# Expert biases as one rounded product over stacked halves of the routing weights, in an adaLN attention and mixture-of-experts block

## The chip, the cores and the metric

The kernel runs on one core of one Trainium2 chip. The metric is the device time of one execution in microseconds (us), the median of three runs. Its engines are TensorE (PE, with weight loads as PEld), VectorE (DVE), ScalarE (ACT), GpSimd (POOL) and SyncE (SP), which issues most DMAs. TensorE's clock has two levels, 1.2 and 2.4 GHz; the profile shows the granted share of the upper one.

## What is computed

One transformer block over 8 batches of 256 tokens with 128 features (2048 tokens, 16 tiles of 128): adaptive layer norm, attention with 16 heads of 8, a residual, a second adaptive layer norm, and a feed-forward part with a shared expert and 8 routed ones, two per token. Cut to what matters here:

```
scores = softmax(xt @ gate_w.T);  idx = top_k(scores + gate_b, 2)
cw = sum_k one_hot(idx_k) * scores[idx_k]                # [token, expert], two entries a token not zero
a  = swiglu((xt @ w1[e].T + b1[e]) * (xt @ w3[e].T + b3[e]))
y  = a @ w2[e].T + b2[e]
routed = sum_e cw[:, e] * y[e];   shared = the same with weight 1
x = x + gb * (routed + shared)
```

The change concerns the term sum_e cw[t, e] * b2[e, d], a product of the weights with the 8 expert biases b2.

## The kernel before

**Attention** runs as a pipeline over the 8 batches (`bodies`): in body b, 16 slots i issue the scores of batch b+1, the exponentials and values of batch b and the projections of batch b+2. Which step stands in which slot is an order written out by hand in constants at the top (lines 50 to 80). The last body (b = 7) also holds the second norm, the gate and the routing of the first three chunks: `top(0, k)` and, in slot 15, `expert_weights(0)` on DVE (line 1077).

**The expert layers** run over NC = 4 chunks c of CW = 512 tokens and in each over NX = 9 experts n (0 is the shared one), k = 9c + n in all. One expert has two half steps, u = 2n for its g part and 2n + 1 for its l part; half step numbers run through the kernel, 18 for each chunk. In a half step TensorE makes two products of 128x512, each from three rounded (fp32r) ones (`product`, lines 1172 to 1174). ACT copies one result with its bias (line 751 for g, 759 for l), DVE multiplies the other with it (1090, 1098) and clamps (1093, 1101), ACT takes the sigmoid (784), POOL weights X by the routing weight (543), DVE multiplies (1138, `weighted`), POOL once more (552, `gate`), and TensorE adds the expert's second layer to bank 6 (`second_layer`, 1449), three experts behind. Three pairs of PSUM banks go round, so TensorE's half step u waits for DVE's u - 3.

**The order around the change.** `beside(half_step)` on each engine inserts the rest of the work by hand: constants ending in `_BY` say behind which half step. On DVE, an even half step's insert comes right behind the clamp of line 1093, on TensorE behind the half step's products, on ACT behind the copy and the previous sigmoid (even) or behind line 759 (odd). All engines take their instructions in order.

**The routing weights.** `cw` is [token, chunk tile, expert] in SBUF. `cwT_chunk(c)` (line 1350) transposes a chunk's four tiles on TensorE into a PSUM bank, 8 rows by 512 tokens, in half steps 1, 1, 17 and 50 for chunks 0 to 3. `cwT_out(c)` (676) copies them on ACT, in the same half steps, to `cwT`, which lies over the attention's output OT. From there they have two uses. SP writes them to DRAM (`weights_out`, 399) and reads each expert's row back over all partitions into `cwB`, a ring of three (414), for POOL's line 543. And `second_layer(c, 0)` starts the sum in bank 6 with b2 times cwT, fp32, 8 rows deep (line 1444): the bias term.

```
pe.wait_ge(cwT_done, c + 1)
pe.matmul(bank[Y_BANK][:], b2[:], cwT[:, c * CW:(c + 1) * CW], start=True, stop=False)
```

This comes in chunk c beside expert 3. SP's queue at the start issues its input loads in a row (lines 358 to 373), the expert weights w13 as the last but one (372). POOL's queue begins with memsets (434 to 439), then masks, and splits w13 into two fp32r halves, expert by expert (443, 445).

Of the kernel before, what the change touches and what calls it, by code (L numbers as in the profile page):

```python
# [25 lines left out]
def block_kernel(nc, x_d, w4_d, cT_d, wmod_d, w13_d, w2_d, b13_d, b2_d, sb2_d, gw_d, gb_d, ident_d, cols_d, rev_d, y_d):  # L26
# [47 lines left out]
    CWT_BY, CWT_OUT_BY = (1, 1, 17, 50), (1, 1, 17, 50)  # L74
# [12 lines left out]
    with ctx:  # L87
# [59 lines left out]
        b2 = sb("b2", [NE, D])  # L147
# [18 lines left out]
        cwT = OT[0:NE].rearrange("p a g s -> p (a g s)")  # L166
# [100 lines left out]
        cwT_mm = sem("cwT_mm")  # L267
        cwT_done = sem("cwT_done")
# [87 lines left out]
        def _(sp):  # L356
# [9 lines left out]
            sp.dma_start(b2[:], b2_d).then_inc(small_in, DMA)  # L366
# [32 lines left out]
            def weights_out(c):  # L399
                sp.wait_ge(cwT_done, c + 1)  # L400
                sp.dma_start(cwd[:, c * CW:(c + 1) * CW], cwT[:, c * CW:(c + 1) * CW]).then_inc(cw_out[c], DMA)
# [5 lines left out]
            def chunk(c):  # L407
# [10 lines left out]
                if 0 < c < EARLY:  # L418
                    weights_out(c + 1)

            weights_out(0)
            weights_out(1)
# [10 lines left out]
        def _(pool):  # L433
# [73 lines left out]
            def body(b, par):  # L507
# [63 lines left out]
        def _(act):  # L571
# [104 lines left out]
            def cwT_out(c):  # L676
                act.wait_ge(cwT_mm, c + 1)
                act.wait_ge(otr_mm, TB * (NB - 1 if c < 2 else NB))
                act.activation(cwT[:, c * CW:(c + 1) * CW], bank[CWT_BANK[c]][0:NE, :], ACT.Identity)\
                 .then_inc(cwT_done, 1)  # L680
# [58 lines left out]
            act.wait_ge(small_in, 6 * DMA)  # L739
# [63 lines left out]
        def _(dve):  # L803
# [120 lines left out]
            def guards(step):  # L924
# [16 lines left out]
                if step == 4:  # L941
                    dve.wait_ge(g_chain, 5)
                    dve.wait_ge(small_in, 6 * DMA)
# [162 lines left out]
            def beside(half_step):  # L1106
# [62 lines left out]
        def _(pe):  # L1169
# [117 lines left out]
            def attendedT(b, par, qt):  # L1287
# [5 lines left out]
                if isinstance(b, int) and b == NB - 1:  # L1293
                    pe.wait_ge(cwT_done, 2)
# [6 lines left out]
            def concatT(b):  # L1301
# [36 lines left out]
            def gate(t):  # L1338
                c, k = t // CT, t % CT
                if t == 0:  # L1340
                    pe.wait_ge(stage_ready, 4 * NB)
                    pe.wait_ge(small_in, 6 * DMA)
# [7 lines left out]
            def cwT_chunk(c):  # L1350
                pe.wait_ge(cw_done, 1 if c < EARLY else 2)
                if c == 0:
                    pe.wait_ge(rt_ready, NB - 1)
                if c == 2:
# [3 lines left out]
                for k in range(CT):  # L1358
                    last = pe.transpose(bank[CWT_BANK[c]][0:NE, k * P:(k + 1) * P], cw[:, c * CT + k, :], ident[:])
# [77 lines left out]
            def second_layer(c, n):  # L1437
                if n == 0:
# [5 lines left out]
                    pe.matmul(bank[Y_BANK][:], b2[:], cwT[:, c * CW:(c + 1) * CW], start=True, stop=False)  # L1444
# [51 lines left out]
            pe.wait_ge(small_in, 6 * DMA)  # L1496
# [58 lines left out]
```

## Time and profile before

| | us |
|---|---|
| Time of three runs | 337.85, 337.9, 338.98 (median 337.9) |
| The profiled execution: its own time | 337.2 |
| Its span, first to last instruction | 335.4 |
| Busy: PE, PEld, DVE, ACT, POOL | 304.9, 222.0, 281.7, 215.1, 206.3 |
| Mean granted clock of TensorE | 0.987 |
| The expert layers, from their first product of line 1172 to the end | 182 to 335 |

Busy times overlap, since the engines run side by side. A row of the timeline has the start in us from the span's start, the duration in us, engine, line, operation, output and inputs, shape and count, and in brackets the idle time before it with the line that ended it; idle times under about 0.15 us are not shown. Matmuls are pipelined, so recorded durations overlap and the pitch from start to start is what a product costs in a stream. A fp32 product is recorded twice, an fp32r product once.

### The profile page before, as it was taken

How to read it: one execution, taken by the hardware profiler on the slowest of the kernel's cores; microseconds unless marked ns; L12 is line 12 of the kernel's file. 1: busy time of each engine (PE TensorE's matmuls, PEld its weight loads, DVE VectorE, ACT ScalarE, POOL GpSimd, SP SyncE). 2: the span in 40 equal slices, each digit the busy share in tenths (PEclk: the TensorE clock that was granted, in tenths of full speed). 3: DMA queues.
4: the chain of work that ended last, by engine and by line, in shares of the span. 5: the costliest groups of instructions: out<-in, count | busy, mean ns of one | idle time of the engine just before them, and what ended most of it. 6: DMA issues, size and time to landing. Idle time of an engine off the chain costs nothing.

```text
span 335.4 us, 6309 instructions
## 1 busy us (share of the span) xinstructions
PE 304.9 (91%) x1884; PEld 222.0 (66%) x1884; DVE 281.7 (84%) x563; ACT 215.1 (64%) x403; POOL 206.3 (62%) x295
## 2 busy tenths in 40 slices
PE   1777898989999899999999999999999997999983
PEld 1645776767777677766676867766767674766751
DVE  6789787888888788888836799999689999999994
ACT  4535878787878889785765744555467664555451
POOL 2174657473755857378683366658977555766681
PEclk9969999999999999999999999999999999999999
DMA  6820000100000000000000222121122111231210
GB/s 184 292 92 3 5 2 5 64 4 5 4 2 5 2 2 2 0 4 4 2 4 0 88 74 65 37 90 56 50 85 66 60 64 47 75 71 63 71 56 31
DMA packets 9579, 15.39 MB, mean 46 GB/s; under 512 B 3112, under 2 KB 3888, under 8 KB 9424
## 3 DMA queue, kind: packets, MB, share of 16 engines
q1 hardware_dynamic: 9408, 14.80, 14.1%
q8 instruction: 13, 0.21, 0.3%
q10 hardware_dynamic: 144, 0.26, 0.3%
q14 instruction: 14, 0.11, 0.2%
HBM read 13.67 MB, written 1.12 MB: 44 GB/s over the span
## 4 chain that ended last, share of the span: by engine, by line
PE 55%; DVE 22%; issue 9%; POOL 7%; ACT 4%; DMA 1%; DVEq 0%; ACTq 0%; POOLq 0%
PE bank L1266 8%; PE bank L1172 8%; PE bank L1238 8%; PE bank L1174 7%; PE bank L1173 7%; PE bank L1250 5%; DVE M L886 5%; PE bank L1449 4%; DVE F L1138 3%; DVE F L1090 3%; DVE F L1098 3%; POOL F L543 2%; DVE F L1093 2%; POOL F L552 2%; PE bank L1298 2%
## 5 line engine op out<-in xcount | busy, mean ns | idle before, releaser
L886 DVE TENSOR_REDUCE M<-bank 128x2 f32<-128x512 f32 x128 | 85.7, 683 | 19.9 <-PE bank L1238 19.1
L635 ACT ACTIVATE F<-bank 128x512 f32<-128x512 f32 x128 | 73.5, 598 | 10.5 <-PE bank L1250 8.8
L552 POOL TENSOR_TENSOR F<-F 128x512 f32<-128x512 f32 x35 | 45.8, 1308 | 52.3 <-DVE F L1138 41.1
L1238 PE MATMUL bank<-Kx,Qst 128*128 128x512 f32 x128 | 59.4, 468 | 7.0 <-DVE M L886 6.7
L751 ACT ACTIVATE F<-bank,b 128x512 f32<-128x512 f32 x36 | 24.8, 689 | 52.9 <-PE bank L1174 52.9
L1250 PE MATMUL bank<-Qst,Kx 128*128 128x256 f32 x256 | 51.8, 285 | 0.0
L1250 PEld LDWEIGHTS bank<-Qst,Kx 128*128 128x128 f32 x256 | 46.9, 189 | 5.7 <-ACT F L635 0.6
L543 POOL TENSOR_TENSOR F<-F,cwB 128x512 f32<-128x512 f32 x32 | 47.2, 1475 | 0.4 <-DVE F L1093 0.4
L462 POOL TENSOR_SCALAR Kx<-stage,cols 128x256 fp32r<-128x256 f32 x96 | 45.0, 486 | 0.0
L459 POOL TENSOR_TENSOR Qst<-stage,zcol 128x256 fp32r<-128x256 f32 x24 | 14.7, 611 | 43.8 <-DVE stage L869 43.8
L1449 PE MATMUL bank<-F,w 128*128 128x512 f32 x72 | 37.3, 601 | 2.7 <-POOL F L552 2.5
L1266 PE MATMUL bank<-F,Vb 128*32 128x256 f32 x512 | 34.3, 385 | 2.9 <-ACT F L635 2.9
L1238 PEld LDWEIGHTS bank<-Kx,Qst 128*128 128x128 f32 x128 | 25.0, 195 | 16.9 <-DVE M L886 11.4
L1172 PE MATMUL bank<-Kx,w13h 128*128 128x512 f32 x72 | 34.4, 477 | 0.9 <-DVE F L1098 0.9
L618 ACT ACTIVATE hiS<-bank,cols 128x512 fp32r<-128x512 f32 x32 | 23.4, 732 | 17.8 <-PE bank L1174 15.8
L1172 PE MATMUL bank<-stage,w13h 128*128 128x512 f32 x72 | 33.6, 466 | 0.2 <-DVE F L1098 0.2
L1101 DVE TENSOR_SCALAR F<-F 128x512 f32<-128x512 f32 x36 | 31.4, 873 | 1.2
L759 ACT ACTIVATE F<-bank,b 128x512 f32<-128x512 f32 x36 | 24.7, 686 | 6.8 <-PE bank L1174 6.6
L1090 DVE SCALAR_TENSOR_TENSOR F<-bank,b,F 128x512 f32<-128x512 f32 x36 | 26.6, 740 | 2.6 <-ACT F L751 2.5
L1138 DVE SCALAR_TENSOR_TENSOR F<-F 128x512 f32<-128x512 f32 x36 | 25.5, 708 | 3.9 <-POOL F L543 3.8
L1174 PE MATMUL bank<-Kx,w13h 128*128 128x512 f32 x72 | 28.4, 394 | 0.0
L1174 PE MATMUL bank<-stage,w13h 128*128 128x512 f32 x72 | 28.3, 393 | 0.0
(147 smaller groups left out, 621.6 us busy)
## 6 DMA issues: line engine op xcount, KB each, us to landing
cwB<-cw_scratch SPq DMA_DIRECT2D x32, 256.0 KB, 3.2
F<-in_w SPq DMA_DIRECT2D x1, 2304.0 KB, 10.0
Qst<-mhl SPq DMA_DIRECT2D x64, 4.0 KB
xs<-in_x SPq DMA_DIRECT2D x3, 256.0 KB, 4.3
out_y<-ga_b SPq DMA_DIRECT2D x3, 256.0 KB, 3.5
w<-in_w SPq DMA_DIRECT2D x1, 576.0 KB, 10.9
ga_b<-ga_scratch SPq DMA_DIRECT2D x1, 512.0 KB, 4.0
xs<-in_x ACTq DMA_DIRECT2D x1, 256.0 KB, 4.2
```

Source lines behind the costliest of these rows:

```text
L462: last = pool.tensor_scalar(Kx[:, par, J * g + j, :], stage[:, 1, g, :].bitcast(fp32), cols[:, 3 + j:4 + j], 0.0, ALU.mult, ALU.add)
L543: pool.tensor_tensor(X[r], pg[r], cwB[:, r, :], ALU.mult).then_inc(x_ready, 1)
L552: pool.tensor_tensor(av[r], X[r], sg[r], ALU.mult).then_inc(a_ready, 1)
L635: act.activation(pt[i % PE_RING], bank[ST_BANK + i % 2][:], ACT.Exp, scale=SCALE)\
L886: dve.tensor_reduce(out=M[:, par, i % 2, 2 * (i // 2):2 * (i // 2) + 2], in_=bank[S_BANK + i % 2][:].rearrange("p (a k) -> p a k", a=2), a ...
L1090: dve.scalar_tensor_tensor(out=pg[r], in0=bank[2 * ((2 * n) % R) + 1][:], scalar=b13[:, n, 2:3], in1=t1g[r], op0=ALU.add, op1=ALU.mult).th ...
L1172: pe.matmul(out, hi, rhi, start=True, stop=False)
L1174: return pe.matmul(out, hi, rlo, start=False, stop=True)
L1238: pe.matmul(bank[S_BANK + i % 2][:], Qst[par][:, g, qt * P:(qt + 1) * P], Kx[:, par, 2 * pair:2 * pair + 2, :].rearrange("p a b -> p (a b) ...
L1250: last = pe.matmul(bank[ST_BANK + h % 2][:, k * S:(k + 1) * S], Kx[:, par, h, k * P:(k + 1) * P], Qst[par][:, h // J, :], start=True, stop ...
L1266: last = pe.matmul(bank[PV_BANK][32 * j:32 * j + 32, (g % 2) * S:(g % 2 + 1) * S], V[par][:, k, h, :], pt[h % PE_RING][:, k * S:(k + 1) * ...
L1449: last = pe.matmul(bank[Y_BANK][:], w2[:, n, :], av[n % R], start=False, stop=n == NX - 1)
```

## The change

The bias product becomes one fp32r product. An fp32r operand is rounded, so both operands are taken in two parts, and the parts are stacked in rows of one operand each: b2 and cw high and low, in groups of rows that start at 0, 32, 64 (all other rows are zero). For this

- SP loads b2 three times, to rows 0, 32 and 64, after POOL has cleared the tile (a wait on `idle_zero`); POOL rounds it (`split_b2`, at the end of body 0), and DVE replaces rows 32 to 63 by the remainder (body 1, slot 10).
- DVE stacks the weights of a chunk while they are by token, in a new `stacked_weights(c)` of three instructions: the rounded weights to columns 0 to 7 and 32 to 39, the remainder to 64 to 71, the plain fp32 weights to 96 to 103 of `cw3`. It stands behind `expert_weights(0)` for chunk 0 and in DVE's half steps 6, 16 and 48 for chunks 1 to 3.
- TensorE transposes `cw3` instead of `cw`, 128 rows out instead of 8, waiting for `cw3_ready`; chunk 1's transposes go from half step 1 to 8.
- ACT copies twice for each chunk: rows 96 to 103 to `cwF` (fp32, for DRAM), and all 128 rows to `cwT` (fp32r, now over Kx).
- SP writes chunk 1's weights to DRAM behind the eight broadcasts of chunk 0, not ahead of them.

```diff
-    CWT_BY, CWT_OUT_BY = (1, 1, 17, 50), (1, 1, 17, 50)
+    CWT_BY, CWT_OUT_BY, CW3_BY = (1, 8, 17, 50), (1, 8, 17, 50), (None, 6, 16, 48)
+    B2_AT = 10
...
-        cwT = OT[0:NE].rearrange("p a g s -> p (a g s)")
+        cwT = Kx[:, 1, 0:H // 2, :].rearrange("p a b -> p (a b)")
+        cwF = OT[96:96 + NE].rearrange("p a g s -> p (a g s)")
...
-            sp.dma_start(b2[:], b2_d).then_inc(small_in, DMA)
+            sp.wait_ge(idle_zero, 6)
+            for row in (0, 32, 64):
+                sp.dma_start(b2[row:row + NE, :], b2_d).then_inc(small_in, DMA)
...
-                if 0 < c < EARLY:
+                if c < EARLY:
                     weights_out(c + 1)
             weights_out(0)
-            weights_out(1)
...
+            pool.memset(b2[:], 0.0).then_inc(idle_zero, 1)
+            pool.memset(cw3[:].bitcast(fp32), 0.0).then_inc(idle_zero, 1)
+
+            def split_b2():
+                pool.wait_ge(small_in, 8 * DMA)
+                pool.tensor_scalar(b2s[:], b2[:], 1.0, 0.0, ALU.mult, ALU.add).then_inc(b2_split, 1)
...
-                act.activation(cwT[:, c * CW:(c + 1) * CW], bank[CWT_BANK[c]][0:NE, :], ACT.Identity)\
-                 .then_inc(cwT_done, 1)
+                act.activation(cwF[:, c * CW:(c + 1) * CW], bank[CWT_BANK[c]][96:96 + NE, :], ACT.Identity)
+                act.activation(cwT[:, c * CW:(c + 1) * CW], bank[CWT_BANK[c]][:], ACT.Identity).then_inc(cwT_done, 1)
...
+            def stacked_weights(c):
+                T = slice(c * CT, (c + 1) * CT)
+                dve.wait_ge(idle_zero, 6)
+                dve.wait_ge(cw_done, 1 if c < EARLY else 2)
+                if c > 0:
+                    dve.wait_ge(cwT_mm, c)
+                high = cw3[:, :, 0:64].rearrange("p t (r x) -> p t r x", r=2)[:, :, :, 0:NE]
+                dve.tensor_copy(high, cw[:, T].unsqueeze(2).to_broadcast([P, CT, 2, NE])).then_inc(cw_hi, 1)
+                dve.wait_ge(cw_hi, c + 1)
+                dve.tensor_tensor(cw3[:, :, 64:64 + NE], cw[:, T], cw3[:, :, 0:NE].bitcast(fp32), ALU.subtract)
+                dve.tensor_copy(cw3[:, :, 96:96 + NE].bitcast(fp32), cw[:, T]).then_inc(cw3_ready, 1)
...
+                    if at(b, 1) and i == B2_AT:
+                        dve.wait_ge(b2_split, 1)
+                        dve.tensor_tensor(b2s[32:64, :], b2[32:64, :], b2s[32:64, :].bitcast(fp32), ALU.subtract)\
+                           .then_inc(b2_low, 1)
...
                         expert_weights(0)
+                        stacked_weights(0)
...
                     expert_weights(1)
+                if half_step in CW3_BY:
+                    stacked_weights(CW3_BY.index(half_step))
...
             def attendedT(b, par, qt):
-                    pe.wait_ge(cwT_done, 2)
+                    pe.wait_ge(cwT_done, 1)
...
             def concatT(b):
+                if isinstance(b, int) and b == NB - 1:
+                    pe.wait_ge(cwT_done, 2)
...
             def cwT_chunk(c):
-                pe.wait_ge(cw_done, 1 if c < EARLY else 2)
+                pe.wait_ge(cw3_ready, c + 1)
                 if c == 0:
                     pe.wait_ge(rt_ready, NB - 1)
+                if c == 1:
+                    pe.wait_ge(cc_ready, TB * NB)
...
-                    last = pe.transpose(bank[CWT_BANK[c]][0:NE, k * P:(k + 1) * P], cw[:, c * CT + k, :], ident[:])
+                    last = pe.transpose(bank[CWT_BANK[c]][:, k * P:(k + 1) * P], cw3[:, k, :].bitcast(fp32), ident[:])
...
-                    pe.matmul(bank[Y_BANK][:], b2[:], cwT[:, c * CW:(c + 1) * CW], start=True, stop=False)
+                    pe.matmul(bank[Y_BANK][:], b2s[:], cwT[:, c * CW:(c + 1) * CW], start=True, stop=False)
```

The other lines of the diff declare the tiles and semaphores and adjust the counts of `small_in`.

## Rows read from the trace of the kernel before

**Rows 1.** The page: parts 1 and 4, busy time and the chain by engine

```profile
PE 304.9 (91%) x1884; PEld 222.0 (66%) x1884; DVE 281.7 (84%) x563; ACT 215.1 (64%) x403; POOL 206.3 (62%) x295
...
PE 55%; DVE 22%; issue 9%; POOL 7%; ACT 4%; DMA 1%; DVEq 0%; ACTq 0%; POOLq 0%
```

**Rows 2.** Windows by stretch: start:end, length, busy us and count, clock, DMA

```profile
core 0: us, PE busy (x) PEld busy (x) DVE busy (x) ACT busy (x) POOL busy (x), PEclk, DMA share, GB/s
...
192.00:236.00 44.00, 44.00 (x172) 30.22 (x171) 42.79 (x73) 23.35 (x39) 29.76 (x26) 1.00 0.21 65
...
236.00:247.00 11.00, 11.00 (x49) 8.27 (x48) 7.28 (x12) 6.36 (x13) 9.66 (x15) 1.00 0.17 48
...
247.00:308.00 61.00, 58.42 (x226) 39.79 (x225) 59.35 (x99) 34.37 (x57) 39.13 (x30) 1.00 0.23 70
```

**Rows 3.** Timeline of TensorE: start, us, line, operation, tiles, idle before

```profile
184.75 1.03 PE L1359 MATMUL bank<-ident,cw 128*8 128x128 f32 x8
...
194.93 1.12 PE L1444 MATMUL bank<-OT,b 8*128 8x512 f32 x2
...
214.83 0.60 PE L1359 MATMUL bank<-ident,cw 128*8 128x128 f32 x4
...
284.27 0.60 PE L1359 MATMUL bank<-ident,cw 128*8 128x128 f32 x4 [1.36 <-DVE cw L1022]
...
328.44 1.12 PE L1449 MATMUL bank<-F,w 128*128 128x512 f32 x2 [2.51 <-POOL F L552]
```

**Rows 4.** Timeline of DVE, 183 to 225 us

```profile
183.81 0.26 DVE L1022 TENSOR_TENSOR cw<-xn,lg 128x96 f32<-128x96 f32 x1
...
196.70 0.72 DVE L1093 TENSOR_SCALAR F<-F 128x512 f32<-128x512 f32 x1
...
216.25 0.73 DVE L1093 TENSOR_SCALAR F<-F 128x512 f32<-128x512 f32 x1
...
217.29 0.67 DVE L1138 SCALAR_TENSOR_TENSOR F<-F 128x512 f32<-128x512 f32 x1
...
219.53 0.74 DVE L1090 SCALAR_TENSOR_TENSOR F<-bank,b,F 128x512 f32<-128x512 f32 x1
...
224.89 0.43 DVE L1093 TENSOR_SCALAR F<-F 128x512 f32<-128x512 f32 x1
```

**Rows 5.** Timeline of DVE, 308 to 313 us

```profile
308.65 0.75 DVE L1090 SCALAR_TENSOR_TENSOR F<-bank,b,F 128x512 f32<-128x512 f32 x1 [0.41 <-ACT F L751]
...
312.71 0.75 DVE L1090 SCALAR_TENSOR_TENSOR F<-bank,b,F 128x512 f32<-128x512 f32 x1 [0.60 <-ACT F L751]
```

**Rows 6.** The chain in order of time: start, us, what

```profile
25.80 0.21 PE bank L1173
...
183.78 0.23 PE bank L1173
```

**Rows 7.** Timeline of ACT, 187 and 217 us

```profile
187.22 0.69 ACT L751 ACTIVATE F<-bank,b 128x512 f32<-128x512 f32 x1 [0.63 <-PE bank L1174]
...
217.71 0.69 ACT L751 ACTIVATE F<-bank,b 128x512 f32<-128x512 f32 x1 [1.52 <-PE bank L1174]
```

**Rows 8.** Timeline of POOL, start and expert layers

```profile
20.36 0.62 POOL L443 TENSOR_SCALAR w13h<-F 128x512 fp32r<-128x512 f32 x1
...
191.27 1.54 POOL L543 TENSOR_TENSOR F<-F,cwB 128x512 f32<-128x512 f32 x1
...
229.68 1.28 POOL L552 TENSOR_TENSOR F<-F 128x512 f32<-128x512 f32 x1 [0.97 <-DVE F L1138]
```

**Rows 9.** Timeline of DVE at 284 us: a small instruction and the next

```profile
284.02 0.19 DVE L1022 TENSOR_TENSOR cw<-xn,lg 128x32 f32<-128x32 f32 x1
...
284.13 0.68 DVE L1138 SCALAR_TENSOR_TENSOR F<-F 128x512 f32<-128x512 f32 x1
```

**Rows 10.** Timeline of SP's queue: the issue of the expert weights' load

```profile
8.50 0.43 SPq L372 DMA_DIRECT2D F<-in_w  x1
```

**Rows 11.** The page, part 6: KB each, median us from issue to landing

```profile
F<-in_w SPq DMA_DIRECT2D x1, 2304.0 KB, 10.0
```

**Rows 12.** Windows near the start

```profile
20.00:25.00 5.00, 4.84 (x14) 2.91 (x15) 3.77 (x7) 0.66 (x1) 4.27 (x5) 0.50 0.00 0
```

More of the change, by code:

```diff
@@ L146, in block_kernel @@
         b13 = sb("b13", [P, NX, 4])
-        b2 = sb("b2", [NE, D])
+        b2 = sb("b2", [P, D])
+        b2s = sb("b2s", [P, D], f32r)
+        cw3 = sb("cw3", [P, CT, P], f32r)
         sb2 = sb("sb2", [P, 1])
@@ L267, in block_kernel @@
         cwT_mm = sem("cwT_mm")
+        cw_hi = sem("cw_hi")
+        cw3_ready = sem("cw3_ready")
+        b2_split = sem("b2_split")
+        b2_low = sem("b2_low")
         cwT_done = sem("cwT_done")
@@ L400, in weights_out @@
                 sp.wait_ge(cwT_done, c + 1)
-                sp.dma_start(cwd[:, c * CW:(c + 1) * CW], cwT[:, c * CW:(c + 1) * CW]).then_inc(cw_out[c], DMA)
+                sp.dma_start(cwd[:, c * CW:(c + 1) * CW], cwF[:, c * CW:(c + 1) * CW]).then_inc(cw_out[c], DMA)
             def store(c):
@@ L529, in body @@
                     split_w13(b + 3)
+                if at(b, 0):
+                    split_b2()
             for b in range(-2, NB):
@@ L738, in _ @@
             act.wait_ge(w13lo, NX)
-            act.wait_ge(small_in, 6 * DMA)
+            act.wait_ge(small_in, 8 * DMA)
             act.wait_ge(gb_ready, 1)
@@ L942, in guards @@
                     dve.wait_ge(g_chain, 5)
-                    dve.wait_ge(small_in, 6 * DMA)
+                    dve.wait_ge(small_in, 8 * DMA)
                     dve.tensor_scalar(gbias[:], gb_t, sb2[:, 0:1], None, ALU.mult).then_inc(gb_ready, 1)
@@ L1341, in gate @@
                     pe.wait_ge(stage_ready, 4 * NB)
-                    pe.wait_ge(small_in, 6 * DMA)
+                    pe.wait_ge(small_in, 8 * DMA)
                 if t == EARLY * CT:
@@ L1495, in _ @@
             pe.wait_ge(w2_in, DMA)
-            pe.wait_ge(small_in, 6 * DMA)
+            pe.wait_ge(small_in, 8 * DMA)
+            pe.wait_ge(b2_low, 1)
             for c in range(NC):
```

## The prediction

> **What bounds the kernel now.** I read the page's busy shares first, then its chain [rows 1]. TensorE is busy 91% of the 335.4 us and holds 55% of the chain, VectorE (DVE) 84% and 22%. That looks like a kernel in which a cheaper product pays. But a chain names the wait that ended last, not the engine without slack, so I read the expert layers (from 182 us on) by stretches [rows 2]: from 192 to 236 us DVE is busy 42.79 of 44 us, from 247 to 308 us 59.35 of 61, and the timeline shows no wait before any of its instructions there. The rest is the few hundredths between instructions. Only from 236 to 247 us does it rest (7.28 of 11), while GpSimd (POOL), with the Newton steps, is busy 9.66. So DVE paces nearly everything that the change touches, and TensorE runs ahead of it by up to 2 us. The reader should see it in one pair: the ninth expert's last products are through at 214.83 [rows 3], while DVE is at that expert's first clamp at 216.25 [rows 4]. In half step 17 TensorE is thus well ahead of DVE's half step 16. Two short spans differ: the start (half steps 1 to 4), where DVE waits on ScalarE (ACT) and this on TensorE, and about 308 to 313 us, where DVE idles 0.41 and 0.60 us for ACT's copy of TensorE's products [rows 5].
>
> I count times as in the profiled execution (337.2 us, span 335.4). The median of the runs is 337.9, 0.7 higher, and is added at the end.
>
> **The product.** Each of the four bias products takes two records, 1.12 us together as recorded [rows 3], 1.05 in the chain. A rounded product of 512 columns is one record with a pitch of 0.23 (at 183.78 [rows 6]). I take 0.25, so 0.8 us less of TensorE, four times. It shortens the run only where DVE waits for TensorE. For chunk 0 (at 194.93), 1 and 2 DVE, then POOL, is behind: nothing. For chunk 3 it shortens both idles of rows 5, see below.
>
> **The moved transposes.** Half step 1 now has four instead of eight. Four cost 0.44 us (0.60 as recorded [rows 3]), the same with 128 rows out as with 8, since columns set the pitch. TensorE, though, now waits for three more DVE instructions after the weights. The weights are there at 184.07 [rows 4], the stacked ones about 0.58 later, at 184.65, and TensorE arrives at 184.75 [rows 3]. So about 0.06 is lost and 0.37 gained. ACT's copy at 187.22 [rows 7], which waits for TensorE, starts that much earlier, and DVE behind it: **-0.37 us**. ACT does two copies in half step 1 as before; the second is over all 128 rows, 0.69 us as such a copy has [rows 7], and they end by 186.7, before that wait ends. The first weights leave for DRAM after both copies, 0.6 us later, and so does their broadcast. POOL's first use of it starts at 191.27 and takes 1.54 [rows 8]; it slips by 0 to 0.6, thus ends between 192.8 and 193.4, and DVE wants it at about 193.3. Hidden, or 0.1. Chunk 1's weights now queue on SP behind eight broadcasts, hence some 20 us later, but their first broadcast waits anyway until POOL is through with expert 7.
>
> **DVE's new instructions.** A small DVE instruction is followed by an independent one 0.11 us after its start (284.02 to 284.13 [rows 9]), and at their duration plus 0.03 when chained. The copy of 64 numbers I put at 0.2 to 0.25, the subtraction and the plain copy at 0.11 each before the next. That makes **+0.45** in half step 6, **+0.53** in 16, **+0.58** in 48. The bounds are 0.33 (three times 0.11) and 0.8 (each waits out its full 0.2 us, with 0.05 of signal). The first stack, ahead of half step 0, costs nothing more, since DVE then waits for ACT.
>
> **Half step 8.** DVE's clamp of half step 6 starts at 196.70 [rows 4], so 196.33 now, and the stack is ready at about 197.5. TensorE, 0.8 us faster by the product, gets there at about 197.1, waits 0.4, and goes on at 198.1 where it was 198.3 before. DVE sees nothing.
>
> **Half step 17, the decisive one.** Before DVE's step 16 stacks anything it does clamp (216.25) and a statistics step, and only at 217.29 does it take the next [rows 4]. With -0.37 and +0.45 the stack starts at 217.37 and is ready at 217.9. TensorE arrives at about 214.5 and stands for **3.4 us** (before, no wait). What is queued behind: the second-layer product, then chunk 1's first products, then ACT's copy, then DVE. In the trace it is 2.88 us from the transposes at 214.83 to ACT's copy at 217.71 [rows 3, 7], and a DVE that waits for such a copy starts when its 0.69 us are over, say 0.72 after its start. So DVE's next product, at 219.53 before [rows 4], comes at 217.98 + 2.88 + 0.72 = 221.6. DVE itself would be free at 220.1. So 2 us of TensorE's lead become **1.5 us of DVE idle**, and DVE stands 2.1 later (-0.37 + 0.45 + 0.53 + 1.5). One part comes back: the clamp behind it takes 0.73 while POOL works (216.25) and 0.43 while it rests (224.89 [rows 4]), and POOL rests after this idle: **-0.3**. Then POOL's long run from 229.68 begins, and it waits for DVE (0.97 idle before it [rows 8]). It moves with DVE, and its slack to TensorE is no cover. Nothing is absorbed up to chunk 3.
>
> **Half steps 48 to 50.** TensorE already waits here for the weights (1.36 us before 284.27 [rows 3]), and 0.58 is added to this wait and to DVE alike. At 304 us the product gives 0.8 back to TensorE. DVE's two idles were 1.01; they shrink by 0.8, all that TensorE gives: net **-0.2**.
>
> **The start.** Two more small loads and the wait for POOL's clearing push the load of the expert weights from 8.50 to 9.4 us [rows 10]. It lands 10.0 us after its issue [rows 11], so at 19.4, and POOL first splits them at 20.36 [rows 8]: hidden. In the attention DVE has one more subtraction, 0.1 at most 0.2; POOL's split lies in its rests. **+0.1**.
>
> Sum: -0.37 + 0.45 + 0.53 + 1.5 - 0.3 - 0.2 + 0.1 = **+1.7 us**: 338.9 in the profile, 339.6 for the median.
>
> **Rivals.** (A) *TensorE's clock falls in the new wait.* From 20 to 25 us 0.50 is granted [rows 12], 1.2 GHz, and at 25.80 a product of 256 columns has a pitch of 0.21, about what 512 columns have at 2.4 GHz at 183.78 [rows 6]. The longest rest at full clock in the trace is 2.51 us before 328.44 [rows 3], and the clock stayed. The new one is 3.4 us and lies beyond it. If the clock falls to 1.2 GHz, the 2.7 us of work between the wait and ACT's copy take up to 5.4, or some 1.3 more if it returns in between; DVE pays all of it. I take +2: 341.6. The Trainium skill ("TensorE: Matmul & The Clock Gate", section on why this matters) asks that no such rest stand between bursts of products, since the clock then goes back to half; by this rule the time is this rival's. The row at 328.44 does not show it, at a shorter rest. Chance 0.25.
>
> (B) *TensorE does not stall.* If its lead at half step 17 is gone, because the wait at half step 8 or a later DVE releases it late, then only DVE's instructions count: -0.37 + 0.45 + 0.53 - 0.2 + 0.1 = +0.5, 338.4. Rows 3 and 4 speak against it: a lead of 2 us for which nothing that the change does makes up. Chance 0.2.
>
> (C) *The chain is right and TensorE paces.* Then the product's 0.8 pays twice, at 195 and 304 us where it lies on the chain, and half step 1 gives 0.37: -2.0, so 335.9, faster. It wins if DVE has over 2 us of slack from 192 to 217 us. The 42.79 of 44 us say no. It is also what remains if the waits on DVE come out free. Chance 0.06.
>
> That the product keeps its two passes is possible, but changes 0.2 us only.
>
> **Chances.** Forecast 0.47, A 0.25, B 0.2, C 0.06, and 0.02 for a mishap at the start. A change of 0.5%, 1.7 us, is about what a measurement of this kernel can tell. The forecast lies on that bound, so I split it nearly in half (0.21 within, 0.26 slower). Faster 0.06; within 0.20 + 0.21 = 0.41; slower 0.26 + 0.25 + 0.02 = 0.53. The forecast alone spans 338.6 (idle 1.2, stacks by the lower bound) to 340.6 (stacks by the upper bound). The range takes in B and A: 338.0 to 342.4.
>
> **What would show it.** Right: TensorE idle for 3 us or more before the transposes of half step 17, ACT's copy behind it 3 us later than before, DVE idle about 1.5 us before its ninth-to-tenth expert product, everything behind it shifted by some 2 us, and both idles near 308 and 312 us together under 0.4. Rival A: granted clock under 1 near 218 us and pitches of 0.43. Wrong: TensorE arriving at half step 17 after DVE's stack, or DVE with idle time between 192 and 217 us, which would mean that the product is worth something there. A stack that costs DVE over 0.8 us would put the size off, not the mechanism.

## The result and the profile after

The changed kernel takes 343.9 us (median of 4 runs, 342.46 to 344.22) beside 337.9 for the kernel before on the same chip, a ratio of 1.0148 [1.0113, 1.0184]. A second measurement on another chip, beside the experiments below, gave 344.07 and 1.0139 [1.0111, 1.0167]. The ratios here compare runs with runs and are not the quotients of the medians, which is 1.0178 in the first measurement and 1.0149 in the second. The changed kernel is slower, and its time lies outside the predicted range of 338.0 to 342.4. The profiled execution took 343.97 us, with a span of 342.1 and a mean granted clock of 0.964 (before: 335.4 and 0.987).

The page's parts 1 and 4 answer to [rows 1]:

```profile
PE 306.8 (90%) x1880; PEld 224.2 (66%) x1880; DVE 283.4 (83%) x576; ACT 217.9 (64%) x407; POOL 207.4 (61%) x298
...
PE 49%; DVE 24%; issue 11%; POOL 8%; ACT 5%; DMA 1%; POOLq 1%; DVEq 0%; ACTq 0%
```

TensorE has four records less and yet 1.9 us more of busy time. Windows of the kernel after show the stretches that differ (the same stretches as [rows 2], then four of 5 us):

```profile
core 0: us, PE busy (x) PEld busy (x) DVE busy (x) ACT busy (x) POOL busy (x), PEclk, DMA share, GB/s
192.00:236.00 44.00, 40.09 (x157) 28.75 (x156) 40.02 (x74) 23.39 (x39) 26.33 (x20) 0.96 0.22 66
...
247.00:308.00 61.00, 57.49 (x221) 39.55 (x219) 56.79 (x100) 35.20 (x58) 38.65 (x31) 0.97 0.20 66
215.00:220.00 5.00, 1.84 (x9) 1.38 (x8) 4.90 (x11) 1.28 (x3) 3.19 (x3) 0.86 0.13 42
220.00:225.00 5.00, 5.00 (x17) 3.17 (x16) 1.91 (x4) 2.70 (x5) 2.17 (x2) 0.80 0.20 73
...
290.00:295.00 5.00, 5.00 (x15) 3.29 (x14) 4.90 (x7) 1.75 (x3) 4.04 (x4) 0.66 0.17 59
...
335.00:340.00 5.00, 3.45 (x7) 1.11 (x6) 1.01 (x3) 1.02 (x2) 0.00 (x0) 0.50 0.00 0
```

From 192 to 236 us DVE is busy 40.02 us, where it was 42.79: it now rests. And the granted clock (the column before the DMA share) is below 1 near 220, near 290 and at the end. Before, the first two stretches had 1.00. TensorE's timeline, which answers to [rows 3], has the waits (lines 1209 to 1211 are the products, 1400 the transposes, 1485 the bias product, 1490 the second layer):

```profile
185.39 0.65 PE L1400 MATMUL bank<-ident,cw 128*128 128x128 f32 x4
...
195.13 0.40 PE L1485 MATMUL bank<-Kx,b2s 128*128 128x512 f32 x1
...
198.52 0.66 PE L1400 MATMUL bank<-ident,cw 128*128 128x128 f32 x4 [0.75 <-DVE cw L1052]
...
218.87 1.11 PE L1400 MATMUL bank<-ident,cw 128*128 128x128 f32 x4 [3.16 <-DVE cw L1052]
219.78 1.91 PE L1490 MATMUL bank<-F,w 128*128 128x512 f32 x2
220.71 1.41 PE L1209 MATMUL bank<-stage,w13h 128*128 128x512 f32 x1
221.92 0.46 PE L1210 MATMUL bank<-stage,w13l 128*128 128x512 f32 x1
222.22 0.40 PE L1211 MATMUL bank<-stage,w13h 128*128 128x512 f32 x1
...
289.18 0.66 PE L1400 MATMUL bank<-ident,cw 128*128 128x128 f32 x4 [1.95 <-DVE cw L1052]
...
290.85 0.63 PE L1210 MATMUL bank<-Kx,w13l 128*128 128x512 f32 x1
291.28 0.63 PE L1211 MATMUL bank<-Kx,w13h 128*128 128x512 f32 x1
291.70 1.91 PE L1490 MATMUL bank<-F,w 128*128 128x512 f32 x2
...
334.01 3.35 PE L1490 MATMUL bank<-F,w 128*128 128x512 f32 x4 [2.51 <-POOL F L569]
```

TensorE stands for 3.16 us before the transposes of half step 17. The four then take 1.11 us as recorded, where the same four take 0.65 at 185.39, the second layer takes 1.91 instead of 1.02, and only at 222.22 is the pitch back at 0.23. A like stretch follows the wait of 1.95 us in half step 50, with a pitch of 0.43 (290.85 to 291.28), though there the transposes themselves still take 0.66 and the clock falls a little later. DVE's timeline answers to [rows 4, 5] (line 1125 the product of the g part, 1128 its clamp, 1049 to 1052 the stack, 1175 `weighted`):

```profile
217.30 0.71 DVE L1128 TENSOR_SCALAR F<-F 128x512 f32<-128x512 f32 x1
...
218.33 0.17 DVE L1049 CAST cw<-cw 128x64 fp32r<-128x64 f32 x1
218.53 0.19 DVE L1051 TENSOR_TENSOR cw<-cw 128x32 fp32r<-128x32 f32 x1
218.64 0.17 DVE L1052 COPY cw<-cw 128x32 f32<-128x32 f32 x1
218.73 0.68 DVE L1175 SCALAR_TENSOR_TENSOR F<-F 128x512 f32<-128x512 f32 x1
...
224.06 0.75 DVE L1125 SCALAR_TENSOR_TENSOR F<-bank,b,F 128x512 f32<-128x512 f32 x1 [3.02 <-ACT F L768]
...
314.22 0.75 DVE L1125 SCALAR_TENSOR_TENSOR F<-bank,b,F 128x512 f32<-128x512 f32 x1 [0.27 <-ACT F L768]
...
318.28 0.75 DVE L1125 SCALAR_TENSOR_TENSOR F<-bank,b,F 128x512 f32<-128x512 f32 x1 [0.59 <-ACT F L768]
```

A stack takes 0.40 us of DVE here (218.33 to 218.73), and the idle behind it is 3.02 us, twice what I had forecast. ACT's copy that ends it starts at 223.33, where it was at 217.71 [rows 7]. In the start of the chunk POOL, too, has a wait (compare 191.27 in [rows 8]):

```profile
192.79 1.29 POOL L560 TENSOR_TENSOR F<-F,cwB 128x512 f32<-128x512 f32 x1 [1.22 <-DMA cwB<-cw_scratch]
```

**Where the time went.** DVE makes 36 g products, k = 9c + n from 0. How late each one starts against the same one of before shows the place of each loss. "End" is the time from the last one's start to the end of the span. Every value comes from the rows of DVE's timeline of one profiled execution, so a row of the table is one run and not a median.

| kernel | k=0 | 1 | 4 | 8 | 9 | 10 | 24 | 25 | 26 | 30 | 32 | 35 | end |
|---|---|---|---|---|---|---|---|---|---|---|---|---|---|
| after | 0.74 | 0.26 | 1.06 | 1.06 | 4.53 | 4.24 | 4.31 | 4.90 | 5.79 | 5.86 | 5.57 | 5.57 | 12.77 |
| e9 (after, again) | 2.72 | 2.26 | 2.72 | 2.72 | 4.66 | 4.37 | 4.44 | 5.04 | 5.92 | 6.02 | 5.73 | 5.73 | 12.81 |
| e1, no wait in 17 | -0.09 | -0.56 | -0.05 | -0.05 | 0.37 | 0.35 | 0.45 | 1.04 | 1.86 | 1.94 | 1.64 | 1.64 | 12.70 |
| e10, none in 50 | 0.13 | -0.35 | 0.23 | 0.23 | 3.66 | 3.37 | 3.43 | 4.02 | 4.00 | 3.99 | 3.14 | 3.43 | 13.21 |
| e2, none in both | 0.17 | -0.31 | 0.16 | 0.16 | 0.59 | 0.58 | 0.67 | 1.25 | 1.24 | 1.23 | 0.38 | 0.67 | 12.77 |
| e3, 17 filled | -0.21 | -0.68 | -0.22 | -0.20 | 1.78 | 1.49 | 1.57 | 2.18 | 2.17 | 2.19 | 1.34 | 1.63 | 12.61 |
| e4, before + long wait | 0.32 | 0.32 | 0.33 | 0.35 | 2.46 | 2.18 | 2.05 | 2.05 | 2.04 | 2.07 | 2.05 | 2.05 | 11.59 |
| e11, before + short wait | 1.01 | 1.01 | 1.03 | 1.02 | 3.78 | 3.49 | 3.37 | 3.37 | 3.37 | 3.38 | 3.37 | 3.38 | 12.66 |
| e5, product fp32 | 1.07 | 0.58 | 1.20 | 1.21 | 1.63 | 1.62 | 1.61 | 2.20 | 2.18 | 2.16 | 1.30 | 1.58 | 12.76 |
| e6, stacks twice | 1.60 | 1.12 | 2.13 | 2.12 | 3.08 | 3.07 | 3.13 | 4.25 | 4.23 | 4.22 | 3.37 | 3.65 | 13.19 |
| e7, weights out early | 0.31 | -0.17 | 0.30 | 0.31 | 0.73 | 0.72 | 0.76 | 1.34 | 1.32 | 1.33 | 0.50 | 0.79 | 12.75 |
| e8, stacks on POOL | 0.79 | 0.31 | 0.36 | 0.37 | 0.37 | 0.37 | 0.68 | 1.27 | 1.24 | 1.24 | 0.39 | 0.68 | 12.76 |
| e12, moves alone | 0.49 | 0.07 | 0.09 | 0.11 | 0.12 | 0.10 | 0.15 | 0.13 | 0.11 | 0.10 | -0.48 | -0.46 | 11.60 |

Read the row of the kernel after in steps. Start +0.74; half step 1 -0.48; POOL's wait for its broadcast +0.34 (between k = 1 and 3), the stack in half step 6 +0.46 (from 3 to 4); half step 17 +3.47, a stack and an idle of 3.02; clamp -0.29; little up to k = 24 (+0.07); the stack in 48 +0.59; half step 50 +0.89; then +0.07 and -0.29; and the end, which took 11.64 us before, +1.13. That makes the 6.7 us between the spans, 5.0 more than the forecast of 1.7.

### The profile page after: what moved, and what is told of

Same layout as the page of the kernel before. It is cut to its first block, busy times and chain, and to the rows that moved or that the text cites. A ratio compares the mean times of both kernels' runs of the same rounds, so it can differ in the third digit from the quotient of the medians.

```text
span 342.1 us, 6328 instructions
## 1 busy us (share of the span) xinstructions
PE 306.8 (90%) x1880; PEld 224.2 (66%) x1880; DVE 283.4 (83%) x576; ACT 217.9 (64%) x407; POOL 207.4 (61%) x298
## 3 DMA queue, kind: packets, MB, share of 16 engines
HBM read 13.68 MB, written 1.12 MB: 43 GB/s over the span
## 4 chain that ended last, share of the span: by engine, by line
PE 49%; DVE 24%; issue 11%; POOL 8%; ACT 5%; DMA 1%; POOLq 1%; DVEq 0%; ACTq 0%
PE bank L1303 8%; PE bank L1275 8%; PE bank L1209 6%; PE bank L1211 6%; PE bank L1210 6%; PE bank L1287 5%; DVE M L903 5%; PE bank L1490 4%; DVE F L1125 3%; DVE F L1133 3%; POOL F L560 3%; DVE F L1175 3%; DVE F L1128 2%; PE bank L1335 1%; PE bank L1320 1%
## 5 line engine op out<-in xcount | busy, mean ns | idle before, releaser
L1275 PE MATMUL bank<-Kx,Qst 128*128 128x512 f32 x128 | 60.4, 475 | 7.6 <-DVE M L903 6.3
L1490 PE MATMUL bank<-F,w 128*128 128x512 f32 x72 | 39.7, 639 | 2.5 <-POOL F L569 2.5
L1209 PE MATMUL bank<-Kx,w13h 128*128 128x512 f32 x72 | 35.0, 487 | 1.3 <-DVE F L1133 1.3
L1209 PE MATMUL bank<-stage,w13h 128*128 128x512 f32 x72 | 34.5, 479 | 0.2 <-DVE F L1133 0.2
L1211 PE MATMUL bank<-Kx,w13h 128*128 128x512 f32 x72 | 28.7, 398 | 0.0
L1210 PE MATMUL bank<-Kx,w13l 128*128 128x512 f32 x72 | 28.5, 396 | 0.0
```

The source lines that it names most:

```text
L1209: pe.matmul(out, hi, rhi, start=True, stop=False)
L1210: pe.matmul(out, lo, rhi, start=False, stop=False)
L1211: return pe.matmul(out, hi, rlo, start=False, stop=True)
L1275: pe.matmul(bank[S_BANK + i % 2][:], Qst[par][:, g, qt * P:(qt + 1) * P], Kx[:, par, 2 * pair:2 * pair + 2, :].rearrange("p a b -> p (a b) ...
L1490: last = pe.matmul(bank[Y_BANK][:], w2[:, n, :], av[n % R], start=False, stop=n == NX - 1)
```

## The experiments

Twelve runs, in four groups (e1 to e4, e5 to e8, e9 to e11, e12); those of one group ran on the same chip with the kernel before. Groups ran on different chips, so ratios are compared and not times. The prediction's forecast (an idle of 1.5 us at full clock) and its rival A (the clock falls in the wait) are the theories that most of them tell apart.

**e1, no wait in half step 17.** Chunk 2's transposes and copy come three half steps later, when the stack has long been ready.

```diff
-    CWT_BY, CWT_OUT_BY, CW3_BY = (1, 8, 17, 50), (1, 8, 17, 50), (None, 6, 16, 48)
+    CWT_BY, CWT_OUT_BY, CW3_BY = (1, 8, 20, 50), (1, 8, 20, 50), (None, 6, 16, 48)
```

> The changed kernel with chunk 2's transposes and copies in half step 20 instead of 17, when DVE's stack (half step 16) has long been there; all work is the same. Theory (TensorE's wait in half step 17, and the low clock behind it, cost most): no TensorE idle over 0.5 us before these transposes, granted clock 1.00 from 210 to 230 us, DVE's tenth product not 4.5 but about 1.4 us later than before, so the time falls by about 3.1 us, to 340.8. Rival (DVE's nine added instructions and the extra copies cost it): the time stays within 0.7 us of 343.9, because all of them are still there.

340.23 us (338.92 to 342.18), ratio 1.0046 [1.0016, 1.0076]. Against the changed kernel's 1.0139 some 3 us are gone. The table has it at one place: from k = 8 to 9 the delay grows by 0.42, the stack alone, and not by 3.47. The wait of half step 50 is still there, and behind it the clock falls:

```profile
285.32 1.11 PE L1400 MATMUL bank<-ident,cw 128*128 128x128 f32 x4 [1.95 <-DVE cw L1052]
...
287.51 0.63 PE L1209 MATMUL bank<-Kx,w13h 128*128 128x512 f32 x1
287.93 0.63 PE L1210 MATMUL bank<-Kx,w13l 128*128 128x512 f32 x1
```

**e2, no wait in 17 and 50.**

```diff
+    CWT_BY, CWT_OUT_BY, CW3_BY = (1, 8, 20, 53), (1, 8, 20, 53), (None, 6, 16, 48)
```

> As the run before, and chunk 3's transposes and copies in half step 53 instead of 50. Theory: the second fall of the clock, near 290 us, goes as well, another 1 us or so: 339.5 to 340.0. If the low clock at the end (335 to 340 us) hangs on these too, 1 us more. Rival (the stacks cost it): no change against the changed kernel beyond 0.7 us.

339.24 us (338.59 to 340.39), ratio 1.0012 [0.9987, 1.0037]: not told apart from the kernel before. Nothing of the fall near 290 us is left (the delay stays at 1.25 from k = 25 to 30). Taking both waits away thus removes the regression, as far as an interval of about 0.9 us either way can tell; e1's and e2's intervals overlap, so the second wait's share rests on the table.

**e3, the wait in 17 filled.** The same late transposes, but TensorE works meanwhile: twelve products into the bank that the transposes overwrite.

```diff
             def cwT_chunk(c):
+                if c == 2:
+                    pe.wait_ge(rt_ready, NB)
+                    for k in range(12):
+                        pe.matmul(bank[CWT_BANK[c]][:], w13h[:, 0, 0:P], H2h[0], start=True, stop=True)
                 pe.wait_ge(cw3_ready, c + 1)
```

> The changed kernel with 12 more products of 512 columns in half step 17, into the bank that the transposes overwrite, ahead of TensorE's wait for the stack: the wait for DVE stays, but TensorE works for 2.7 of the 3.2 us. Theory: the clock stays at 1.00 near 220 us, and DVE's idle before its tenth product is 1.5 to 1.7 us instead of 3.0; the time falls by 1.4 us or a little more, to about 342.4. Rival (the low clock is not what adds to the wait): idle stays at 3.0, time 343.9.

340.71 us (339.82 to 341.71), ratio 1.0060 [1.0038, 1.0082]. Only 0.49 us of rest remain before the transposes, which then take their 0.66, and DVE's idle is half as long:

```profile
221.31 0.75 DVE L1125 SCALAR_TENSOR_TENSOR F<-bank,b,F 128x512 f32<-128x512 f32 x1 [1.48 <-ACT F L768]
```

This is the pipeline's price alone, since the transposes start 2.38 us after DVE's product k = 8 here and 2.34 in the changed kernel. In this profile half step 50 has its wait (1.97 us before line 1404) and no fall behind it, which the expectation had not foreseen: it put the time 1.4 us under the changed kernel's, and by the ratios it is 2.7 under. Without that fall the two idles of [rows 5] are gone:

```profile
310.37 0.74 DVE L1125 SCALAR_TENSOR_TENSOR F<-bank,b,F 128x512 f32<-128x512 f32 x1
...
314.05 0.74 DVE L1125 SCALAR_TENSOR_TENSOR F<-bank,b,F 128x512 f32<-128x512 f32 x1
```

In e4 and e11, which have the old product and the same place for chunk 3's transposes, they are still there, 0.38 to 0.40 and 0.59 to 0.60. From k = 30 to 35 the delay shrinks by 0.56 here and by 0 to 0.02 there. So beside an unmoved half step 50 and at full clock the cheaper product seems to give something, as the prediction said, though no run parts it from the stack there. In the changed kernel, with the fall, the delay shrinks by 0.29.

**e4, the kernel before with a wait of the same length.** No stack, no new product; TensorE waits for DVE's eighth `weighted`.

```diff
             def cwT_chunk(c):
                 pe.wait_ge(cw_done, 1 if c < EARLY else 2)
+                if c == 2:
+                    pe.wait_ge(yx_ready, 8)
```

> The kernel before with one wait more and nothing else: in half step 17 TensorE waits, before the transposes, for DVE's eighth product of line 1138 (yx_ready 8), which ends at about 218.0, so 3.1 us. Theory: the clock falls behind it, DVE idles 2.5 to 3 us before its tenth product and the time rises by 2.5 to 3.5 us over 337.9, to about 341. Rival 1 (a wait alone is absorbed, as DVE's stacks make the difference): under 1 us. Rival 2 (the wait costs, the clock does not fall): plus 1.5 us, 339.4.

Five runs: 339.22, 340.46, 341.99, 342.04, 342.48; ratio 1.0083 [1.0046, 1.0121]. The profiled one is the fastest, with a granted clock of 1.00 from 215 to 225 us:

```profile
218.39 0.60 PE L1361 MATMUL bank<-ident,cw 128*8 128x128 f32 x4 [3.04 <-issue]
218.82 1.02 PE L1451 MATMUL bank<-F,w 128*128 128x512 f32 x2
```

A rest of 3.04 us, and the clock stays; DVE idles 2.06 us all the same. So the wait alone slows the kernel before. By how much differs from run to run: the four others have no trace, only a lower mean clock (0.969 to 0.983 beside 0.989), which fits falls in them but does not show where.

**e5, the product back in fp32.** e2 with both operands of the bias product read as fp32.

```diff
-                    pe.matmul(bank[Y_BANK][:], b2s[:], cwT[:, c * CW:(c + 1) * CW], start=True, stop=False)
+                    pe.matmul(bank[Y_BANK][:], b2s[:].bitcast(fp32), cwT[:, c * CW:(c + 1) * CW].bitcast(fp32), start=True, stop=False)
```

> The kernel without the two waits (half steps 20 and 53) with its bias product read as fp32 instead of rounded, so again two records of TensorE, over 128 rows. What the product alone is worth. Theory (DVE paces, TensorE counts only at 308 and 313 us): TensorE 0.8 us later at 304 us, DVE's idles of 0.4 and 0.6 us come back, nothing in chunks 0 to 2; 0.8 us more than 339.2, so 340.0. Rival (TensorE paces chunk 0 too): 1.6 us or more, 340.8. Rival 2 (the product was never worth anything): 339.2.

339.84 us (338.98 to 341.19), ratio 1.0003 [0.9980, 1.0025]. TensorE's timeline shows the product near its old price, 0.85 us to the next one instead of 0.23 (before, 1.05 from 194.93 on):

```profile
195.45 1.02 PE L1485 MATMUL bank<-Kx,b2s 128*128 128x512 f32 x2
196.30 1.02 PE L1490 MATMUL bank<-F,w 128*128 128x512 f32 x2
```

Nobody waits for it. The distance to e2 is 0.90 at k = 0 and 0.91 at k = 35 (0.92 at k = 32; in between it reaches 1.04, where POOL waited 1.05 us for its broadcast). The expectation missed here: it had the idles near 308 and 312 us come back, for 0.8 us, and the rows show none. So with both groups of transposes moved the product is worth nothing in chunk 3 either.

**e6, each stack twice.** e2 with the three stacking instructions issued once more, into a dead tile (short form):

```diff
+                dve.tensor_copy(highx, cw[:, T].unsqueeze(2).to_broadcast([P, CT, 2, NE])).then_inc(cw_hix, 1)
+                dve.wait_ge(cw_hix, 2 * c + 1)
+                dve.tensor_tensor(cw3x[:, :, 64:64 + NE], cw[:, T], cw3x[:, :, 0:NE], ALU.subtract)
+                dve.tensor_copy(cw3x[:, :, 96:96 + NE], cw[:, T]).then_inc(cw_hix, 1)
+                dve.wait_ge(cw_hix, 2 * c + 2)
```

> The kernel without the two waits with DVE's three stacking instructions made twice for each chunk, the first time into a dead part of V. What the stacks cost. Theory: DVE's products shift by 0.45 after half step 6, 0.45 more after 16, 0.55 more after 48, all of it to the end: 1.4 us more, 340.7. Rival (small instructions in gaps cost nothing): 339.2.

342.71 us (342.40 to 342.88), ratio 1.0074 [1.0045, 1.0104]. Each doubled stack adds 0.53 us to what e2 has (k = 3 to 4: 0.99 beside 0.45; 8 to 9: 0.96 beside 0.43; 24 to 25: 1.12 beside 0.58), and nothing of it comes back by k = 35: 1.55 us in all, where 1.4 was expected. DVE's instructions count in full.

**e7, weights to DRAM after ACT's first copy.** e2, and SP waits for the plain copy alone (cut; the copy raises the new `cwF_done`).

```diff
-                sp.wait_ge(cwT_done, c + 1)
+                sp.wait_ge(cwF_done, c + 1)
```

> The kernel without the two waits, where SP's write of the weights waits for ACT's first copy (the plain rows) alone, not for both. Theory: the first broadcast lands 0.6 us earlier, POOL's wait for it (1.2 us) falls to 0.6, DVE's clamp beside it no longer meets POOL (0.43 instead of 0.76 us), 0.3 us less: 338.9. Rival: hidden, 339.2.

340.58 us (339.15 to 341.56), ratio 1.0010 [0.9990, 1.0029]. POOL's first use starts without a wait at 191.13, as before (191.27). In e2 it waited 0.60 for the broadcast and DVE lost nothing by it, so there was nothing to win. The 0.34 lost in the changed kernel's profile belongs to a wait of 1.22; in e9's, with 0.60, it is 0.01 (from k = 1 to 3). The cost is 0 to 0.34, by the DMA of the run.

**e8, the stacks of chunks 1 and 2 on POOL.** e7, with the stacks made by four operations on POOL (the rounded weights in two) at the start of the expert layers, into dead tiles (short form):

```diff
+            for c in (1, 2):
+                pool.tensor_scalar(high[:, :, 0, :], cw[:, T], 1.0, 0.0, ALU.mult, ALU.add)
+                pool.tensor_scalar(high[:, :, 1, :], cw[:, T], 1.0, 0.0, ALU.mult, ALU.add)
...
+                pool.tensor_tensor(cw3[:, :, 64:64 + NE], cw[:, T], cw3[:, :, 0:NE].bitcast(fp32), ALU.subtract)\
+                 .then_inc(cw3_pool, 1)
```

> As the run before, and the stacks of chunks 1 and 2 are made by POOL in its rest before the first expert (from 183 us on), into dead V, so DVE stacks only chunks 0 and 3. Theory: DVE's 0.45 and 0.4 us go, POOL's instructions end before its first use at 190 us: 338.0, a quarter of a per cent under the kernel before. Rival (POOL's new work delays its first product, or meets DVE's clamps): 338.9 or more.

339.32 us (338.84 to 342.07), ratio 0.9996 [0.9967, 1.0024]. The delay no longer grows at k = 4 and 9. Between k = 10 and 24 it grows by 0.31, where e2 has 0.09; the cause of these 0.2 us is open. As fast as the kernel before, not faster.

**e9, the changed kernel again; e10, without the wait in 50 alone.** e9 has no edit.

```diff
+    CWT_BY, CWT_OUT_BY, CW3_BY = (1, 8, 17, 53), (1, 8, 17, 53), (None, 6, 16, 48)
```

> The changed kernel itself, beside the runs of the two others of this group and of the kernel before. The theory (the wait in half step 17 of about 3.2 us costs DVE 1.5 us at full clock and 3.0 with the fall, the wait of 1.95 us in half step 50 brings a second fall of 0.9, the end a third) expects a ratio of 1.010 to 1.018 and times that scatter over 3 us with the clock. Rival: that the 6 us of the first measurement were a matter of that chip; then the ratio is under 1.008 here.

344.07 us (341.44 to 344.63), ratio 1.0139 [1.0111, 1.0167]. The profiled execution is the most telling of all. TensorE's rest is as long as in the first profile, and the clock stays:

```profile
220.54 0.66 PE L1400 MATMUL bank<-ident,cw 128*128 128x128 f32 x4 [3.16 <-DVE cw L1052]
221.03 1.02 PE L1490 MATMUL bank<-F,w 128*128 128x512 f32 x2
```

and DVE's timeline has the forecast's idle to 0.03 us:

```profile
224.19 0.75 DVE L1125 SCALAR_TENSOR_TENSOR F<-bank,b,F 128x512 f32<-128x512 f32 x1 [1.47 <-ACT F L768]
```

Two executions of one kernel with the same wait thus differ by 1.55 us of idle, and the clock is what differs there. In half step 50 this one has the fall too (0.66 from 290 to 295 us). (It lost 2 us more at the start: k = 0 is at +2.72.)

> As the changed kernel, but the transposes of chunk 3 go from half step 50 to 53, so that TensorE does not wait for the stack there; the wait in half step 17 stays. If the fall at 290 us comes from the wait in half step 50, it is gone, DVE's delay stays flat from its 25th to its 30th product, and the time is 0.9 to 1.2 us under that of the unchanged changed kernel. If the fall of half step 17 is what leads to it, it comes anyway, and the time is the same within 0.4. Delay at the tenth product in both cases as in the changed kernel: +4 to +4.5 us with a fall, +2.5 without.

343.37 us (342.24 to 344.06, 4 runs), ratio 1.0142 [1.0121, 1.0162]. The profile does what the theory says. The wait in half step 17 has its fall, and the fall at 290 us is gone:

```profile
218.05 1.12 PE L1400 MATMUL bank<-ident,cw 128*128 128x128 f32 x4 [3.17 <-DVE cw L1052]
...
290.00:295.00 5.00, 5.00 (x23) 3.48 (x22) 4.90 (x8) 3.20 (x5) 4.04 (x4) 1.00 0.00 1
```

and the delay stays at 4.0 from k = 25 to 30. The time does not follow: the median is 0.7 lower than e9's, the ratio no lower. With four runs that scatter by 1.8 us, the second wait's price isn't settled by times.

**e11, the kernel before with a shorter wait.** TensorE waits for DVE's clamp of half step 16.

```diff
+                if c == 2:
+                    pe.wait_ge(gm_ready, 9)
```

> The kernel before, with one wait added for TensorE ahead of the transposes of half step 17: for DVE's clamp of half step 16. TensorE waits about 1.9 us there, with no other change. By the pipeline alone ACT's copy comes at 219.7 and DVE's tenth product at 220.5, so 0.5 us of idle at half step 17 (0.7 over the kernel before, less 0.2 of the clamp), time +0.5. If the clock falls after so short a wait too, pitches of 0.43 stand behind it, DVE idles 1.5 us or more, and the time is +2 or more. If length is what decides, the clock stays.

340.36 us (339.15 to 341.57), ratio 1.0041 [1.0024, 1.0059]. The profiled execution is the slowest of the eight, 341.57:

```profile
218.08 0.60 PE L1361 MATMUL bank<-ident,cw 128*8 128x128 f32 x4 [2.07 <-issue]
218.51 1.75 PE L1451 MATMUL bank<-F,w 128*128 128x512 f32 x2
219.27 1.41 PE L1172 MATMUL bank<-stage,w13h 128*128 128x512 f32 x1
...
220.91 0.63 PE L1174 MATMUL bank<-stage,w13h 128*128 128x512 f32 x1
221.34 0.63 PE L1172 MATMUL bank<-stage,w13h 128*128 128x512 f32 x1
```

A rest of 2.07 us is followed by a pitch of 0.43, and DVE idles 2.72 us. So it is not the length that decides: 3.04 and 3.16 held in e4 and e9, 2.07 fell here. The median, +1.35 us, lies between the two branches of the expectation.

**e12, the moves alone.** The kernel before, fp32 product and no stacks, with chunk 1's transposes in half step 8 and chunk 3's in 53 (and the waits and SP's order that go with them, as in the change).

```diff
-    CWT_BY, CWT_OUT_BY = (1, 1, 17, 50), (1, 1, 17, 50)
+    CWT_BY, CWT_OUT_BY = (1, 8, 17, 53), (1, 8, 17, 53)
```

> The kernel before with its own fp32 bias product and no stacks, but with the moves that the experiments left as good: chunk 1's transposes and copy in half step 8, chunk 3's in 53. Theory: the products from the second to the 24th start 0.45 to 0.5 us earlier relative to the first than in the kernel before, nothing is added in half steps 6, 16 and 48, and TensorE's wait of 1.36 us in half step 50 is gone, which DVE does not see; so a ratio of 0.997 to 1.000 against the kernel before. Rival: that TensorE's fp32 product in chunk 0, now 0.4 us nearer to DVE, or the transposes in half step 8 make DVE wait; then the 0.45 is lost by its tenth product and the ratio is 1.000 to 1.003.

337.42 us (336.64 to 338.54, 12 runs) beside 338.24 for the kernel before, ratio 0.9976 [0.9958, 0.9994]: the only kernel of all that is faster than before, by some 0.8 us. It keeps -0.42 in half step 1. In chunk 3 it wins 0.58 more (from k = 30 to 32), which I had not expected: the idles of [rows 5], 0.41 and 0.60, are 0 and 0.20:

```profile
308.27 0.74 DVE L1089 SCALAR_TENSOR_TENSOR F<-bank,b,F 128x512 f32<-128x512 f32 x1
...
312.23 0.75 DVE L1089 SCALAR_TENSOR_TENSOR F<-bank,b,F 128x512 f32<-128x512 f32 x1 [0.20 <-ACT F L750]
```

The likely cause is the move of chunk 3's transposes out of half step 50, where TensorE waited 1.36 us [rows 3], 20 us earlier; e4 and e11 keep it there and keep the idles. e12's other edits act some 100 us earlier, but the move was not tried alone.

## Why the prediction was wrong

**The step that failed is the choice in half step 17.** The prediction took the clock of 2.4 GHz for the work behind the wait and gave the fall to 1.2 GHz 0.25. In the changed kernel's first profile the clock fell: products at about half the speed behind 218.87, as rival A had said. Rival A's price for this fall, 2 us out of a span of 1.3 to 2.7, was a little high; it was 1.55 (3.02 us of idle against e9's 1.47). Its total of 341.6 was still 2.3 too low, since it had only this one fall.

**What no part of the prediction had** is that half step 50 could bring the same. The added 0.58 us was counted as delay alone. The wait of 1.94 us that it makes (1.36 + 0.58; measured, 1.95) got no fall, since it lies under the 2.51 us that had kept the clock. Between k = 25 and 35 the delay grows by 0.60 in e1, with the fall, and shrinks by 0.55 in e3, with the same wait and no fall: 1.15 us. The times agree with this. Without a fall in 17 or 50 the pipeline's price is that of e3's profile, 1.84 us from k = 0 to 35, and e3's ratio, 1.0060, is 2.0 us. The changed kernel's 1.0139 on the second chip is 4.7 us. The remaining 2.7 are the two falls, 1.55 and 1.15, if they come in nearly every run. That last is inference: e3's other runs have no trace, and there are two traces of the changed kernel, one with both falls and one with the second only (e10, the same up to half step 50, had the first). In the first profile, the 5.0 us above the forecast are 1.44 in half step 17, 1.46 in half steps 48 to 50 and chunk 3, 1.13 at the end, 0.64 at the start, 0.34 for POOL's broadcast and 0.07 before k = 24, less 0.09 of small terms.

**The terms of the sum, one by one.**
- Bounds: DVE paces. e6 shows it (a doubled stack costs its full 0.53), and e5 (0.6 us more of TensorE cost nothing). Rival C is out. The product saves TensorE 0.82 (1.05 to 0.23), as taken.
- The moved transposes: -0.37 forecast, -0.46 to -0.49 measured, in all kernels with stacks and the move. POOL's first broadcast was "hidden, or 0.1": 0 or 0.34.
- The stacks: 0.45, 0.53, 0.58 forecast; 0.46, 0.42 (e1, where no idle hides it), 0.59 measured.
- Half step 8: a wait of 0.75 instead of 0.4, and DVE saw nothing of it, as said.
- Half step 17 at full clock: rest 3.4 forecast, 3.16 measured; idle 1.5 forecast, 1.47 and 1.48 measured; -0.3 for the clamp, -0.29 measured. Rival B (no stall) is out.
- Half steps 48 to 50: net -0.2 forecast. Without a fall it is +0.06 in e3 (from k = 24 to 35): both idles are gone, but the delay shrinks by 0.56 and not by 0.8. With a fall it is +1.26 in the kernel after. The sign named for this step, both idles under 0.4 together, holds in e3 and fails in the changed kernel, where they are 0.27 and 0.59.
- The start: +0.1 forecast, +0.74 in the first profile, but the runs don't show this as a cost of the change. k = 0 lies between -0.21 and +2.72 in the kernels with the changed start, and between 0 and +1.01 in those with the old one.
- The end: forecast as unchanged. It is 12.77 against 11.64, by the clock (0.50 from 335 us on), after the same rest of 2.51 us. It is partly a matter of the run: after a rest of 2.51 to 2.53 us the kernel after, e1, e9 and e11 have the long end (12.66 to 12.81), the kernel before, e4 and e12 the short one (11.6), and e11 is the kernel before but for one wait. The seven in which that rest is longer (2.87 us in e5, 2.92 in e3, 3.5 to 3.6 in e2, e6, e7, e8 and e10) have 12.6 or more. Whether the kernel before has the long end in part of its runs its one trace doesn't show. One figure speaks for it: e2's span is 1.8 us over that trace's, while the interval of its ratio ends at 1.0037, 1.25 us.

The rule from the Trainium skill that the prediction weighed ("TensorE: Matmul & The Clock Gate", section on why this matters: leave no rest as long as this one between bursts of products, or the clock goes back to half) would have given the better forecast. The traces agree with it in most cases but not in all. In the changed kernel and in e10 the clock fell behind 3.16 and 3.17 us in half step 17, and the five rests of 3.5 to 3.6 us at the end are followed by the low clock. In e9 and e4 it stayed behind 3.16 and 3.04, and in e11 it fell behind 2.07. The prediction set one row against the rule, the 2.51 us before 328.44. This row was a poor witness: in four of the seven profiles with that rest at that place it is followed by the low clock.

## What to carry to other kernels

A wait put on TensorE in the middle of a dense stretch can cost twice: the lead it takes away, which a timeline priced to a few hundredths here, and the clock for the first products behind it, some 1.1 to 1.6 us here. Of the nine waits of 1.95 to 3.17 us in half steps 17 and 50, six were followed by a fall; the three of 1.36 to 1.37 were not. One rest in one profile that kept its clock is no evidence, as the clock fell behind the same rest in other runs; count such a fall as likely, and price every such wait, also those already there that grow. The remedy was cheap: let TensorE take up what it waits for three half steps later. And before a product is made cheaper, ask who waits for it: here at most two idles in chunk 3 did, and they shrank by as much when the transposes moved. That move, without touching the product, gave the only gain (0.9976).

## What I had not expected of the hardware

- The same rest of TensorE keeps or loses the clock from one execution to the next: 3.16 us in two profiles of one kernel, 1.11 us for the four transposes behind it in one and 0.66 in the other; 1.95 and 1.97 us in e1 and e3, fall and no fall; 2.51 to 2.53 at the end, an end of 11.6 or of 12.7 us. The traces don't show what decides it.
- This is likely part of what spreads the runs. The kernel before itself took 337.3 to 341.7 us on the chips used here; in the group of e5 to e8 its fastest run, 338.01, has a mean clock of 0.989 and its slowest, 341.71, 0.973. e4's five runs of one program cover 3.3 us.
- The start alone can move the expert layers by 2 us between two runs of one kernel. At 34 us e9 is level with the first profile (ACT's instruction at 33.94 comes 0.01 earlier). Then its granted clock is 0.70 in the window from 35 to 40 us, where the first profile has 1.00, and ACT's instruction at 37.20 us comes 1.41 later. Another 0.58 is added at 58 us with the clock at 1.00 in both, where a subtraction of DVE (line 874) takes 1.00 us instead of 0.43.
